# Two-layer graph network on one core: corrected rows stored ahead of the feature reload, last scan store cut in four

**Trace summary.** One profiled execution on the slowest core, in us unless ns is written; L12 is line 12 of the kernel. 1 busy time (PEld: TensorE's weight loads), 2 busy tenths in 40 slices (PEclk: granted clock), 3 DMA queues, 4 the chain that ended last, 5 costly groups with the idle time before them and its releaser, 6 DMA issues.

```text
span 4159.1 us, 111849 instructions
## 1 busy us (share of the span) xinstructions
PE 3591.8 (86%) x32178; PEld 2629.3 (63%) x32178; DVE 3052.9 (73%) x10228; ACT 2073.5 (50%) x6098; POOL 2600.7 (63%) x2692
## 2 busy tenths in 40 slices
PE   5446599999999999759999999999999976999999
PEld 5113266666666666556666666666666656777777
DVE  5878888998898899729898899889889875111111
ACT  3434466666666666526666666666666654000000
POOL 5777777777777777667777777777777755000000
PEclk9666699999999999859999999999999995999999
DMA  4334354555544545434545544554554553766776
GB/s 136 105 103 124 109 165 150 148 163 163 157 148 155 163 148 163 138 90 145 154 147 163 161 152 148 161 163 148 158 155 148 162 157 105 257 235 237 268 280 213
DMA packets 222272, 670.29 MB, mean 161 GB/s; under 512 B 77458, under 2 KB 83873, under 8 KB 202753
## 3 DMA queue, kind: packets, MB, share of 16 engines
q1 hardware_dynamic: 123348, 452.28, 31.6%
q0 software_dynamic: 84992, 132.32, 13.8%
q10 hardware_dynamic: 13612, 82.69, 5.7%
HBM read 420.16 MB, written 246.90 MB: 160 GB/s over the span
## 4 chain that ended last, share of the span: by engine, by line
POOL 26%; PE 25%; issue 22%; DVE 12%; DMA 11%; DVEq 1%; ACT 1%; POOLq 1%; SPq 1%; ACTq 0%
POOL rows L625 24%; PE psum L1127 14%; DMA rows<-table,idx 8%; DVE scanned L1527 3%; PE psum L1196 3%; POOL agg L695 2%; DVE win_key L1511 2%; DMA slabs<-new_slab 2%; PE psum L1186 2%; PE psum L1207 2%; PE psum L1103 2%; DVE rank_hot L1696 2%; DVE psum L1518 1%; PE psum L1258 1%; DVE xs L1568 1%
## 5 line engine op out<-in xcount | busy, mean ns | idle before, releaser
L625 POOL DMA_INDIRECT rows<-table,idx x2512 | 2433.7, 969 | 811.2 <-issue 731.1
L1527 DVE SCALAR_TENSOR_TENSOR scanned<-scanned,maskf,psum 128x96 f32<-128x96 f32 x3232 | 984.3, 305 | 17.2 <-issue 9.0
L905 ACT ACTIVATE lo_off<-iota_k,loT 128x128 f16<-128x128 f16 x2400 | 789.9, 396 | 52.3 <-issue 45.6
L1511 DVE TENSOR_SCALAR win_key<-iota_k,keyT 128x392 bf16<-128x392 f16 x2400 | 800.5, 334 | 1.5
L1258 PE MATMUL psum<-win_key,win_lo 128*128 128x392 bf16 x2400 | 548.4, 338 | 238.3 <-DVE win_key L1511 223.1
L1186 PE MATMUL psum<-w_edge,attr 128*128 128x384 f32 x1620 | 711.8, 528 | 15.2 <-DMA attr<-in_attr_s_dram 12.3
L1196 PE MATMUL psum<-tparts,xs 128*128 128x288 bf16 x4410 | 605.8, 293 | 59.2 <-ACT gone L950 57.8
L1518 DVE TENSOR_TENSOR psum<-rows,psum 128x384 f32<-128x384 f32 x628 | 348.1, 554 | 363.8 <-DMA rows<-table,idx 173.0
L1196 PE MATMUL psum<-tparts,hot_odd 128*128 128x288 bf16 x4508 | 600.5, 287 | 12.9 <-issue 12.9
L1207 PEld LDWEIGHTS psum<-gone,xs 128*128 128x128 bf16 x12960 | 570.4, 98 | 64.8 <-issue 53.9
L1258 PEld LDWEIGHTS psum<-win_key,win_lo 128*128 128x128 bf16 x2400 | 210.4, 99 | 612.9 <-issue 315.1
(11 more groups left out here) (191 smaller groups left out, 2156.5 us busy)
## 6 DMA issues: line engine op xcount, KB each, us to landing
slab<-slabs SPq DMA_DIRECT2D x100, 1568.0 KB, 6.6
scanned_rows<-scanned SPq DMA_DIRECT2D x202, 768.0 KB
slabs<-new_slab ACTq DMA_DIRECT2D x50, 1568.0 KB
route<-routes SPq DMA_DIRECT2D x186, 322.5 KB
attr<-in_attr_s_dram SPq DMA_DIRECT2D x204, 256.0 KB
rows<-table,idx POOLq DMA_INDIRECT x2512, 2.5
table<-msg SPq DMA_DIRECT2D x20, 240.0 KB
out_dram<-xs ACTq DMA_DIRECT2D x9, 240.0 KB
```

The lines of the kernel that those rows point to most:

```text
L625: pool.indirect_dma_start(rows[:, g, k, :], None, table, bass.IndirectOffsetOnAxis(ap=idx[:, g, k:k + 1], axis=0)).then_inc(landed(c, g)[0 ...
L905: last = nc.scalar.activation(lo_off[:, r, :], iota_k[:, 0:P], ACT.Abs, bias=loT[:, ds(at + r, 1)], scale=-1.0)
L1511: return nc.vector.tensor_scalar(win_key[:, w % 2, r, :], iota_k[:, 1:], keyT[:, ds(at, 1)], None, ALU.is_equal)
L1527: nc.vector.scalar_tensor_tensor(scanned[:, par, s, :], before, m, ps_e[g][:, k * D:(k + 1) * D], ALU.add, ALU.max).then_inc(stepped, 1)
```

**Starting point.**

| what | value |
|---|---|
| time, median of 3 runs | 4158.45 us (4154.39 to 4159.19) |
| the profiled execution's own time | 4161.56 us |
| its span | 4159.1 us |
| TensorE busy, share of the span | 86% |
| VectorE, GpSimd, ScalarE busy | 73%, 63%, 50% |
| issues of `scanned_rows<-scanned` | 202, 768 KB each |
| granted TensorE clock, mean | 0.929 |
| store of the 48 KB of corrected rows, first convolution, in the chain that ended last | 1.52 us |

**Computes.**

```python
def _egnn_conv(x, src, dst, edge_attr, W_msg, W_edge, W_root, b):
    msg = x[src] @ W_msg + edge_attr @ W_edge
    agg = jax.ops.segment_max(msg, dst, num_segments=x.shape[0])
    agg = jnp.where(jnp.isneginf(agg), 0.0, agg)
    return agg + x @ W_root + b

def _sage_conv(x, src, dst, W_self, W_neigh, b):
    agg = _mean_agg(x, src, dst, x.shape[0])      # segment sum / degree
    return x @ W_self + agg @ W_neigh + b

h = jnp.maximum(_layernorm(x), 0.0)
c1 = leaky_relu(_egnn_conv(h, ..., W1_msg, W1_edge, W1_root, b1))
x = x + leaky_relu(_egnn_conv(c1, ..., W2_msg, W2_edge, W2_root, b2))
h = jnp.maximum(_layernorm(x), 0.0)
h = relu(_sage_conv(h, ..., W_self1, W_neigh1, b1))
x = x + _sage_conv(h, ..., W_self2, W_neigh2, b2)
```

**Modification.** Two things change in SyncE's program. Behind the second convolution the store of the corrected rows is issued ahead of the reload of `xs`, where it was issued behind it. And in each of the first two convolutions the last turn's store of 768 KB becomes four of 192 KB, each issued when its group of four steps is done; to single out that turn, the last four turns of SyncE's loop are written out behind the loop. The count of stores in one of the two semaphores grows by three in each convolution.

```diff
@@ -416,7 +416,7 @@
         EVEN, ODD = -(-TURNS // 2), TURNS // 2
 
         def stores_before(pairs, c, par):
-            return (pairs + (c * (EVEN, ODD)[par] + 1)) * 16
+            return (pairs + (c * (EVEN + GPI - 1, ODD)[par] + 1)) * 16
 
         @block.sync
         def _(sp):
@@ -432,19 +432,28 @@
             def load_attr(i, c, par):
                 sp.dma_start(attr[:, par, :], attr_s[ds(i * P, P), :]).then_inc(attr_in[par], 16)
 
-            def edge_turn(i, c, par, first=False):
+            def edge_turn(i, c, par, first=False, last=False):
                 if c in MAXC:
                     if not first:
                         sp.wait_ge(es_made, es_no(i, c, 0))
                     load_attr(i + 1, c, 1 - par)
-                sp.wait_ge(stepped, steps_before(i, c, STEPS))
-                sp.dma_start(scanned_rows[0:EP, :].rearrange("(p l) d -> p (l d)", p=P)[:, ds(i * (STEPS * D), STEPS * D)],
-                             scanned[:, par, :, :].rearrange("p s d -> p (s d)")).then_inc(scanned_stored[par], 16)
+                if last:
+                    for g in range(GPI):
+                        store_steps(i, c, par, g * CPG, (g + 1) * CPG)
+                else:
+                    store_steps(i, c, par, 0, STEPS)
+
+            def store_steps(i, c, par, begin, end):
+                sp.wait_ge(stepped, steps_before(i, c, end))
+                sp.dma_start(scanned_rows[0:EP, :].rearrange("(p l) d -> p (l d)", p=P)[:, ds(i * (STEPS * D) + begin * D, (end - begin) * D)],
+                             scanned[:, par, begin:end, :].rearrange("p s d -> p (s d)")).then_inc(scanned_stored[par], 16)
 
             def edge_turns(c, begin, end):
-                with sp.Fori(begin, end) as j:
+                with sp.Fori(begin, end - 1) as j:
                     for q in range(4):
                         edge_turn(j * 4 + (q + 1), c, (q + 1) % 2)
+                for q in range(4):
+                    edge_turn((end - 1) * 4 + (q + 1), c, (q + 1) % 2, last=q == 3)
 
             def edge_loop(c):
                 if c in MAXC:
@@ -504,12 +513,16 @@
             def edge_turns_routed(c):
                 sp.wait_ge(hot1_made, hot1_no(FIRST[c], c))
                 load_route(FIRST[c] + 1, 0)
-                with sp.Fori((FIRST[c] - 1) // 4, CSLABS) as j:
+                def routed_turn(i, q, last=False):
+                    sp.wait_ge(hot2_made, hot2_no(i, c))
+                    load_route(i + 2, (q + 1) % 2)
+                    edge_turn(i, c, (q + 1) % 2, last=last)
+
+                with sp.Fori((FIRST[c] - 1) // 4, CSLABS - 1) as j:
                     for q in range(4):
-                        i = j * 4 + (q + 1)
-                        sp.wait_ge(hot2_made, hot2_no(i, c))
-                        load_route(i + 2, (q + 1) % 2)
-                        edge_turn(i, c, (q + 1) % 2)
+                        routed_turn(j * 4 + (q + 1), q)
+                for q in range(4):
+                    routed_turn((CSLABS - 1) * 4 + (q + 1), q, q == 3)
 
             def edge_loop_routed(c):
 
@@ -590,8 +603,8 @@
                 edge_loop_routed(1)
             with sp.Else():
                 edge_loop(1)
+            store_fixed(1)
             restore_nodes()
-            store_fixed(1)
             sp.wait_ge(ok_known, 1)
             ok = sp.value_load(ok_i[0:1, 0:1])
             with sp.If(ok):
```

**Estimate beforehand.** The prediction took the scan ends to be bound by a short chain through memory and GpSimd's 50 serial gathers. It summed 2.6 us (first convolution) and 9 us (second) to 11.6 us, so 4147 us, range 4142 to 4154.

**Outcome.** Run time stayed within half a per cent, down by 0.19%.

The changed kernel took 4150.61 us (median of 21 runs, 4143.49 to 4156.53) against 4158.74 us (21 runs, 4154.39 to 4162.95): ratio 0.9981, 95% interval 0.9974 to 0.9988. The medians differ by 8.1 us; by the ratio the change is worth 7.9 us, with an interval of 5.0 to 10.8 us. The prediction was 4147 us, in the range of 4142 to 4154.

The account below looks back on a forecast made before the run.

Parts of the forecast that it names:

- Step 1: Second convolution's end: with the corrected rows stored first, gather of first rows to first agg gather falls 15.05 to 5.86 us.
- Step 2: First convolution's end: only the last 192 KB of the scan store is waited for, 3 us against 5.58, saving 2.6.
- Step 3: Second convolution: the reload, moved back, holds VectorE's first sum and through it the eleventh gather, giving back some 3 us.
- Step 4: Second convolution: the reload starts near 3417 us, shares the DMA engines with gathers and lands at 3431 to 3433 us.
- The feared case: Reload competing with gathers takes over twice 13.5 us, SyncE delivers attributes late: near 4167 us; chance of slower 0.03.

**Why the prediction was right, and where its terms were too large.**

**The main cause.** The kernel became about 8 us faster (4158.74 to 4150.61 us; by the ratio, 0.9981 with an interval of 0.9974 to 0.9988, 7.9 us) mainly because the 48 KB store of the corrected rows (`fixed`, the 128 rows that VectorE makes when the turns over the edges are done) no longer stands behind the 2.4 MB reload of the node features into `xs` in SyncE's queue at the end of the second convolution. GpSimd's chain of 50 gathers into `agg`, which decides when that stage ends, waits for this store. Before, VectorE began the rows at 3419.52 us and their store was issued at 3425.21, behind an issue of the reload that held SyncE for 9.76 us; after, it was issued 0.35 us behind that beginning. With the order changed alone, the tenth and last sum over `agg`, which closes that stage, came 84.85 us after the last scan store, against 90.08 us before: 5.2 us of gain, and 5.0 us (1.2 to 8.7) in whole times. A kernel with the old order but a reload of one tile of 128 rows, which leaves the other 47 tiles as they were, had its first gather 11.71 us after the last scan store instead of 19.83: the reload was what delayed it. The rest comes from the last scan store, cut from one of 768 KB into four of 192 KB: about 1.5 us at the end of the first convolution, and 2.0 us at the end of the second on top of the order.

**Step 1, the order: right in mechanism, about one us too large.** The prediction took the leg from the gather of first rows to the first gather into `agg`, 15.05 us in the second convolution, to become the 5.86 us that the first convolution showed, a gain of 9.2 us. It became 6.71 us, a gain of 8.3. The 5.86 us was a lucky leg: every other undelayed one in these profiles took 6.5 to 6.8 us. In that same execution the scan store ahead of it was slow, 5.58 us from its issue to the gather of first rows, where other whole stores took 4.5 to 5.3 us. Over the five ends with whole stores and no delay, the slower the store's leg (4.51 to 5.58 us), the faster the next (6.79 down to 5.86), and the two together came to 11.28 to 11.71 us. The sum of both is steadier than the parts.

**Step 2, the split: right in size for the quarter, too large for the gain.** A 192 KB store was estimated to take 3 us from issue to the gather behind it; it took 3.0 to 3.4. But the 2.6 us of gain were counted from the slow 5.58 us. Over three profiles with whole stores and three with split ones, the first gather of the first convolution moved from 11.35 us to 9.80 us, and the last sum by 1.5 us (mean 78.93 to 77.39). In the second convolution the scan store's leg fell from 4.78 to 3.04 us, 1.7 us. The Trainium skill, page "DMA: Bandwidth & Descriptors", section "Anatomy of one DMA — SWDGE (gpsimd) path", gives a fixed cost of about 2 us and 436 GB/s for a DMA that GpSimd issues; by this an estimate for the 768 KB and the 192 KB differs by about 1.4 us. These stores are issued by SyncE, and the trace agrees in form: a quarter of the bytes still costs 3.0 to 3.4 us, and the whole store costs 1.7 us more on average. The prediction also held that a still shorter store would gain little, because the carry from TensorE is ready soon after. That was not so: in the changed kernel TensorE's product of the carry was done at 3412.32 us, but the first rows landed at 3415.04, and VectorE stood idle for 3.30 us until they had. An estimate from these two times: a store's leg shorter by up to 2.7 us would still move the corrected rows.

**Step 3, the give-back: right, and rather smaller.** The prediction said that the reload, moved back, would land late and hold the first sum, and through it the eleventh gather; its sum took off some 3 us, its own two times for that gather were 2 us apart. The first sum began 15.0 us after the reload's first issue, and GpSimd waited 2.61 us ahead of the eleventh gather, which came 14.78 us after the first one instead of 12.68: 2.1 us. With the reload cut to one tile this wait was gone and the last sum came 2.7 us earlier (82.89 to 80.19 us after the last quarter's issue): that is what the full reload still costs in its new place. Some 0.8 us of it lies behind the eleventh gather: from there to the last sum pass 58.4 us with the late reload, 57.5 with the short one and 57.6 before.

**Step 4, the reload beside the gathers: right time, wrong reason.** The prediction had the reload land late in part because it shares the DMA engines with the gathers. Sharing slowed the gathers, not the reload. By the trace's DMA packets, the 1536-byte packets of the reload moved for 10.4 us in the changed kernel and 10.8 us with the order changed alone, beside the gathers; with the old order, and no gather into `agg` beside them, they took 10.3 us in the kernel before and 11.2 us with the split alone. The first ten gathers were issued 1.25 us apart all the same, but the first landed 7.9 us after its issue, the fifth 6.7 and the tenth 2.4, where the same ten took 2.4 to 2.7 in the kernel before, and also in the changed kernel with the reload cut to one tile. This cost nothing only because the fifth had landed at 3428.89 us and the reload, which the first sum waits for too, landed at 3430.15. The reload came late because SyncE now waits for the corrected rows before it issues the store and the reload: its first issue came 8.53 us after the last quarter, against 4.83 us after the last scan store before, and some 7.2 us in the prediction. That it still landed where the prediction had it, counted from that store (22.65 us, predicted 21.2 to 23.2), is in part luck. The Trainium skill, page "DMA: Bandwidth & Descriptors", section "🔬 Queues, rings and completion order", says that each DMA engine takes turns between the queues that have work for it. The trace agrees: in the kernel before, SyncE's reload delayed the store behind it in SyncE's own queue by 5.7 us, while in the changed kernel the gathers from GpSimd's queue went on beside the reload, landing late.

**The sum.** Predicted: 2.6 + 9 = 11.6 us. Shown by the profiles: 1.5 us in the first convolution (three profiles each way) and 7.2 us in the second (last sum at 90.08 to 82.89, one profile each), together 8.7, against 7.9 us (5.0 to 10.8) in the times. Of the missing 2.9 us, 1.1 are in the first convolution and 1.8 in the second, there 0.9 in the order's term and 0.9 in the split's; most of both comes from reading the two legs of the first convolution in the execution where one was slow and the other fast. By these profiles the two parts of the change are worth more together than apart: in the second convolution the order alone gave 5.2 us, the split alone 0.9, both 7.2, since a store that is ready earlier gains little while it stands behind the reload. With the reload cut to one tile in both kernels, the order and the split together gave 1.7 us there (81.91 to 80.19). The feared case did not come: the reload took 14.1 us from its first issue to its landing and not twice 13.5, and attributes were not late though SyncE leaves its loop four turns early. From the scan store four turns before the last to the last store or quarter passed 59.98 us in the first convolution (60.37 before) and 60.40 in the second (60.10 before).

**What to carry to other kernels.**

Ahead of a chain that one engine will run through alone, look at what stands in the issuing queue before the transfer that starts it: a small store behind a large load waits for the load's issue, and the two can be swapped. The load then waits for whatever the store waits for: here it was issued 3.7 us later, counted from the last scan store. So ask at once who waits for the load that moved back, and compare its landing with the slack in the chain; here ten gathers (12.7 us) covered all but 2 us of the wait for it. When a leg of such a chain is priced from one execution, take both of its neighbours from the same one, or several executions: a slow store followed by a fast gather was one event here, not a rate for each.

**What was not expected.**

At the end of each scan loop VectorE stands still before its first instruction behind the loop, with nothing in the profile to wait for. The trace of the kernel before, in the second convolution, and of the changed kernel:

```profile
3414.26 0.22 DVE L1921 MEMSET xs<- 128x192 f32 x1 [4.28 <-issue]
```

```profile
3410.97 0.22 DVE L1934 MEMSET xs<- 128x192 f32 x1 [3.11 <-issue]
```

The gap was 4.28 us at all six loop ends with whole last stores, and 2.95 to 3.32 us at the six with split ones, though VectorE's program is the same. It set no end here, since the corrected rows wait for the gather of first rows, which lands later; it does set when the reload may start with the old order. The Trainium skill, page "Runtime: NRT & Kernel Launch", section "Instruction fetch mechanics", says that a taken branch to code outside the window that is loaded makes the engine fetch it by DMA. In each of the twelve gaps the trace has one 16 KB DMA packet of the kind `instruction`, which begins 0.1 to 0.6 us into the gap and is over 1.7 us into it or earlier; the trace does not say for which engine. A fetch that waits for a moving 768 KB store would fit a gap that shrinks when the store is split; but with whole stores the gap stayed at 4.28 us while the store's leg varied from 4.51 to 5.58 us. No run here took the two apart, so the reason stays open.

The reload's second issue, of 106 rows, held SyncE for 8.3 to 10.0 us behind the full reload and for 0.34 to 1.03 us behind a reload of one tile.

The gather of first rows landed 3.6 to 5.1 us after its issue at all twelve ends, where a gather into `agg` of the same 48 KB with no reload beside it landed in 2.4 to 3.0 us. ScalarE's store of 1568 KB (`slabs<-new_slab`), issued 0.4 to 0.7 us after the last scan store or quarter, was moving for most of that time; no run here takes it away, so it is not shown to be the reason.
